# Bias products moved to the head of an expert sum, and an output stage that begins with the first quarter's copy

**Trace summary.** How to read it: one execution, slowest core, us unless ns; L and a number is a source line. 1 busy time by engine, 2 the same in 40 slices (tenths; PEclk the granted TensorE clock), 3 DMA queues, 4 the chain that set the end, 5 groups by cost and what they waited for, 6 DMA issues and landing times.

```text
span 2759.1 us, 27636 instructions
## 1 busy us (share of the span) xinstructions
PE 2117.5 (77%) x7712; PEld 1252.4 (45%) x7713; DVE 1807.6 (66%) x2350; ACT 535.5 (19%) x985; POOL 1840.4 (67%) x1853
## 2 busy tenths in 40 slices
PE   6716778777778778787758888888877888788888
PEld 6703444444444444444424544444544544445334
DVE  7755666666766666666646666666666676667226
ACT  7950111111111111111101222112222221222210
POOL 3156777777777777777667777777777777776000
PEclk9997998999998999999868999999999999999899
DMA  9498999999999999999879999999999999998838
GB/s 330 155 412 284 322 318 327 318 320 323 323 328 328 328 324 324 324 320 318 281 262 323 371 344 339 339 345 343 342 344 341 343 340 341 334 339 315 265 106 327
DMA packets 237825, 876.71 MB, mean 318 GB/s; under 512 B 63260, under 2 KB 64044, under 8 KB 237756
## 3 DMA queue, kind: packets, MB, share of 16 engines
q0 software_dynamic: 143808, 671.74, 69.1%
q1 hardware_dynamic: 66132, 162.17, 16.1%
q10 hardware_dynamic: 27836, 42.21, 4.2%
HBM read 826.10 MB, written 82.00 MB: 329 GB/s over the span
## 4 chain that ended last, share of the span: by engine, by line
DMA 30%; POOL 26%; PE 16%; issue 16%; DVE 8%; ACT 4%; POOLq 0%; DVEq 0%; ACTq 0%; SPq 0%
DMA rows<-table_layer,gidx 27%; POOL rows L664 25%; PE work L1365 5%; DVE acc L1122 5%; PE left L1391 3%; PE left L1440 2%; DMA table_layer<-xstage 2%; ACT logits L729 1%; ACT xsT L718 1%; DVE agg L1122 1%; PE acc L1489 1%; PE fixed L1489 1%; DVE agg L1167 1%; PE left L1489 1%; PE work L1377 1%
## 5 line engine op out<-in xcount | busy, mean ns | idle before, releaser
L664 POOL DMA_INDIRECT rows<-table_layer,gidx x1764 | 1761.6, 999 | 537.9 <-issue 460.4
L1122 DVE TENSOR_TENSOR acc<-acc,rows 128x768 f32<-128x768 f32 x1176 | 1134.3, 965 | 705.9 <-DMA rows<-table_layer,gidx 651.6
L1391 PE MATMUL left<-rows,hot 128*128 128x384 f32 x1960 | 861.9, 569 | 447.0 <-DMA rows<-table_layer,gidx 439.9
L1365 PE MATMUL work<-WT,aggT 128*128 128x384 f32 x2352 | 799.7, 498 | 39.7 <-DVE row_idx L1059 38.2
L1391 PEld LDWEIGHTS left<-rows,hot 128*128 128x128 f32 x1960 | 374.1, 212 | 790.9 <-DMA rows<-table_layer,gidx 619.9
L1365 PEld LDWEIGHTS work<-WT,aggT 128*128 128x128 f32 x2352 | 455.2, 195 | 384.0 <-DVE row_idx L1059 71.5
L788 ACT ACTIVATE acc<-rows 128x768 f32<-128x768 f32 x98 | 79.8, 814 | 674.7 <-DVE agg L1167 593.7
L818 ACT ACTIVATE aggT<-fixed 128x768 f32<-128x768 f32 x98 | 79.5, 811 | 503.3 <-PE fixed L1341 503.3
L805 ACT ACTIVATE xsT<-fixed 128x768 f32<-128x768 f32 x49 | 39.7, 811 | 458.0 <-PE fixed L1352 458.0
L798 ACT ACTIVATE ynext<-hid,dinv 128x768 f32<-128x768 f32 x49 | 45.8, 934 | 342.8 <-DVE hid L1137 342.8
L1167 DVE TENSOR_TENSOR agg<-left,agg 128x768 f32<-128x768 f32 x98 | 93.9, 958 | 8.8
(11 more groups left out here) (307 smaller groups left out, 1251.8 us busy)
## 6 DMA issues: line engine op xcount, KB each, us to landing
self_row<-table_layer SPq DMA_DIRECT2D x98, 384.0 KB, 6.6
rows<-table_layer,gidx POOLq DMA_INDIRECT x1764, 5.7
xstage<-in_x SPq DMA_DIRECT2D x67, 384.0 KB, 8.7
xs<-in_x SPq DMA_DIRECT2D x58, 384.0 KB, 7.5
xnew<-xs SPq DMA_DIRECT2D x49, 384.0 KB, 5.2
table_layer<-ynext SPq DMA_DIRECT2D x48, 384.0 KB, 5.1
table_layer<-xstage ACTq DMA_DIRECT2D x40, 384.0 KB, 11.6
xstage<-xnew SPq DMA_DIRECT2D x21, 384.0 KB, 5.5
```

Of the source, the lines that this page charges most:

```text
L664: pool.indirect_dma_start(rows[:, slot, :], None, table[l][0:ROWS, :], bass.IndirectOffsetOnAxis(ap=gidx[:, k % 2, slot:slot + 1], axis=0) ...
L1122: dve.tensor_tensor(acc[:, :, 0:H] if n < OWN - 1 else halves(agg[:, :]), acc[:, :, 0:H], halves(row), ALU.add).then_inc(S["added"], 1)
L1365: m = pe.matmul(work[:, h, 0:H], aggT[:, kc, :], WT[l][:, kc, h * H:(h + 1) * H], start=kc == 0, stop=kc == KC - 1)
L1391: m = pe.matmul(left[:, h, 0:H], hot[:, b, c, :], rows[:, slot, h * H:(h + 1) * H], start=c == 0, stop=c == LEFT - 1)
```

**Starting point.**

| what | value |
|---|---|
| median of 3 runs | 2765.11 us (2760.42 to 2767.28) |
| the profiled execution's own time | 2760.88 us |
| its span | 2759.1 us |
| PE busy | 2117.5 us, 77% |
| DVE busy | 1807.6 us, 66% |
| POOL busy | 1840.4 us, 67% |
| ACT busy | 535.5 us, 19% |
| mean granted TensorE clock | 0.923 |

**Computes.**

```python
sp = l2_normalize(slot_params, axis=1) * scale
logits = einsum('bmd,dnp->bmnp', Xn, sp)
D = softmax(logits, axis=1)
C = softmax(logits.reshape(b, m, n * p), axis=2).reshape(b, m, n, p)
X_tilde = einsum('bmd,bmnp->bnpd', Xn, D)
H = gelu(einsum('bnpd,ndh->bnph', X_tilde, W_down) + b_down[None, :, None, :])
Y_tilde = einsum('bnph,nhd->bnpd', H, W_up) + b_up[None, :, None, :]
Y = einsum('bnpd,bmnp->bmd', Y_tilde, C)          # then x = x + Y
```

**Change tried.** The two bias products (one for each half of the 768 columns) open the sum in `acc` instead of closing it, and stand ahead of the wait for gelu. The output stage no longer waits for all four quarter copies: tile 0 waits for the first, tile 1 for the second, tile 2 for the fourth. The three PSUM pairs are taken in the order `fixed`, `left`, `acc` instead of `acc`, `fixed`, `left`.

```diff
-        accs = [acc, fixed, left]
+        accs = [fixed, left, acc]
...
             pe.transpose(tp[0:HID, 0, 0:SLOTS], agg[0:SLOTS, 0:HID], ident[0:SLOTS, 0:SLOTS]).then_inc(F["turned"], 1)
+            for h in range(2):
+                pe.matmul(acc[:, h, 0:H], sel[:, :, :].rearrange("p c q -> p (c q)"),
+                          bup[:, h * H:(h + 1) * H], start=True, stop=False)
             pe.wait_ge(F["gelu_done"], 1)
             for n in range(EXPERTS):
                 for h in range(2):
-                    pe.matmul(acc[:, h, 0:H], hid_lhs[:, n, :], wup[:, n, h * H:(h + 1) * H], start=n == 0, stop=False)
-            for h in range(2):
-                m = pe.matmul(acc[:, h, 0:H], sel[:, :, :].rearrange("p c q -> p (c q)"),
-                              bup[:, h * H:(h + 1) * H], start=False, stop=True)
+                    m = pe.matmul(acc[:, h, 0:H], hid_lhs[:, n, :], wup[:, n, h * H:(h + 1) * H],
+                                  start=False, stop=n == EXPERTS - 1)
             m.then_inc(F["up_done"], 1)
...
             turn_c(0)
-            pe.wait_ge(F["y_slots_ready"], 4)
             for g in range(QUADS):
                 if g + 1 < QUADS:
                     turn_c(g + 1)
                 pe.wait_ge(F["c_moved"], g + 1)
                 ts = range(4 * g, min(4 * g + 4, T))
                 for t in ts:
-                    if t >= 3:
+                    if t < 3:
+                        pe.wait_ge(F["y_slots_ready"], (1, 2, 4)[t])
+                    else:
                         pe.wait_ge(F["out_ready"], t - 2)
```

**Forecast.** In the last 96 us TensorE and the steps it waits for were taken to set the end. Gains of 0.6 + 2.8 + 1.2 us less some tenths made 4.1 us: 2761.0 us, range 2756.5 to 2765.5.

**Effect.** New time over old: 0.9982, so close to no change.

| what | before | after |
|---|---|---|
| median, timed side by side (20 runs each) | 2764.22 us (2760.42 to 2768.85) | 2759.39 us (2757.08 to 2761.28) |
| the profiled execution's own time | 2760.88 us | 2757.49 us |
| its span | 2759.1 us | 2755.8 us |
| mean granted TensorE clock | 0.923 | 0.931 |

The ratio is 0.9982, with a 95% interval of 0.9976 to 0.9987: 4.8 us faster, between 3.6 and 6.6 us. That is real and small, 0.17% of the kernel. The two profiled executions were faster than their kernels' medians, by 3.3 us before and 1.9 us after, so their difference is not the timed one.

What follows compares the result with a forecast made beforehand.

Steps and rivals of the forecast that it cites:

- Quarter copies: Ahead of the output: TensorE waits only for the first copy, three (2.8 us) run beside two tiles; gain 2.8 us.
- some tenths: Output stage: VectorE, still copying, adds the first tile late and takes back some tenths at most.
- The clock behind the wait: First output tile: 2.56 us against 1.29 later; with the clock up this gives about 1.2 us.
- with idle time of about 1 us the clock should stay up: TensorE ahead of the first output tile: so short an idle time keeps its clock up, about 1.2 us.
- Bias products: Ahead of the gelu wait: four passes cost 2.6 us, roughly 0.7 hidden; 36 passes begin about 0.65 us sooner; gain 0.6 us.
- the 4.95 us store wait should move forward with them: Output stage: the tiles start stores and reloads, so the 4.95 us store wait comes earlier too.
- The rival in the prediction: Tail: bias passes cost +0.4 us, store wait grows by all TensorE gains; about 2766 us; slower by over 0.3%: 0.03.

Runs made afterwards that it cites:

- the changed kernel's second profile: No edit: the changed kernel run again beside the kernel before, on another chip; 2759.88 us (11 runs), ratio 0.9988.

**Why the prediction was right, and where its terms were off.**

**The outcome.** The kernel became 4.8 us faster (2764.22 to 2759.39 us, 95% between 3.6 and 6.6 us); forecast were 4.1 us and 2761.0 us, inside a range of 2756.5 to 2765.5 us. The main cause is the output part. TensorE used to wait 3.63 us for the last of four copies and now waits 0.98 us for the first. In the profiled pair the fifth output tile starts 6.83 us after the end of the expert sum instead of 11.03 us. With this part alone the kernel took 2760.85 us against 2763.67 us (0.3 to 5.3 us less). The bias products moved alone gave no gain in time: 2765.41 us against 2763.67 us.

**Quarter copies: the output was to start 2.8 us earlier, as three of four copies would run beside it; right.** From the end of the sum to the first output product the time fell from 4.35 to 1.19 us, 3.16 us. Of these, 2.65 us are the shorter wait (3.63 to 0.98 us) and 0.47 us are a transposition of coefficients that no longer stands behind the wait, which the forecast had not counted. The third tile now waits a little for the last copy (1.42 us instead of 1.29), a cost of 0.13 us. The forecast also took off some tenths because VectorE, still copying, would add the first tile late; behind the third tile TensorE waited for no addition, so nothing of that shows.

**The clock behind the wait: with the shorter wait it was to stay up, for 1.2 us; right in the profiled pair, not in every profile.** The first two tiles went from 3.99 to 2.82 us, 1.17 us less, and were alike in the changed kernel's second profile. The idle time ahead of the output has to do with it: with ten filler passes in the old wait and nothing else changed, the first two tiles took 1.29 us each and the kernel 2761.15 us against 2763.67 us. But the step "with idle time of about 1 us the clock should stay up" is too strong. With the output part alone TensorE was idle for 0.83 us and still ran its first two tiles in 2.41 and 2.10 us. The clock stayed up in all three profiles that hold both parts and fell in the only one with the output part alone. Whether the place of the bias products has a share in that, or those executions happened to fall so, stays open.

**Bias products: ahead of gelu they were to fill an idle gap of 0.68 us and give 0.6 us; 0.85 us in their stage, for a reason that was partly wrong.** I took TensorE for slow where the four passes would stand, from a granted clock of 0.83, and priced them at 2.6 us. That 0.83 is a mean over 10 us. In the kernel before, the clock was 1.00 from 2662 to 2664 us, where the gap lies, and fell only among the expert products behind it (0.54 and 0.61 in the next two stretches of 2 us). In the changed kernel the four passes took 1.37 us. The 0.85 us are the gap that is gone (0.66 us in the chain), 0.13 us of cheaper bias products, and 0.05 us of the expert products. Over all eight traces the move is worth 0.85 to 0.91 us between stages at the same clock. In time it did not show by itself: moved alone, the products gave 2765.41 us against 2763.67 us (interval from 0.3 us faster to 4.7 us slower). The profile of that kernel has more of its tail at the lower clock, 1.64 us more in the expert stage than the changed kernel had (15.47 against 13.83 us) and 1.13 us more in the first two output tiles than the kernel before had (5.12 against 3.99 us). Its down products, on the other hand, were 0.26 us shorter. Whether the earlier products bring the slower stages about or those executions happened to fall so stays open. With filler in the wait the move gave 1.1 us less than before where filler without it gave 2.5 us less, in two groups of runs whose intervals overlap. Alone, the two parts gave 1.7 us more and 2.8 us less, and together 4.8 us less and, on another chip, 3.8 us less; the intervals are too wide to say whether they add.

**Stores: the step "the 4.95 us store wait should move forward with them" was the mis-sized one.** It counted nothing lost. In truth those 4.95 us were a transfer in the chain, of which TensorE stood still for only 0.87 us; afterwards it stood still twice for 1.26 us in all, and of 4.20 us won by the fifth tile 3.54 us reached the end. With the 16 loads of residual tiles left out of the changed kernel these waits vanished, the stage took 66.23 us instead of 68.02 us, and the time was 2757.52 us, against 2759.39 and 2759.88 us with the reloads. The rival in the prediction, that the store wait would take back all of TensorE's gain, had the mechanism right and the size wrong: 0.66 us.

**The sum by the traces:** 0.85 us of the bias stage, 4.20 us of the start of the output (3.16 + 1.17 - 0.13), less the 0.66 us lost behind it, make 4.4 us, against 4.1 us forecast and 4.8 us timed. That the forecast came so near is partly luck: the half microsecond that it took off for VectorE did not arise, and stood where the loss by stores and the third tile's wait belonged, 0.79 us in all. The profiled spans differ by only 3.3 us, since the down products, whose code is the same, took 1.40 us longer in that execution of the changed kernel. The granted clock around them was 0.83 over 20 us, and 0.91 before. The profiled execution of the kernel before was also a fast one, 3.3 us under its median: of eight profiles, of this kernel and six variants of it, it is the only one in which both the down products and the expert sum were at the faster of their two levels.

The Trainium skill, on the page "TensorE: Matmul & The Clock Gate", section "Part 1: The HAM clock gate", says that the number of matmuls at the lower clock is "run-variable" for one and the same kernel. The traces agree: the changed kernel's 24 down products took 10.92 us in one profile and 10.67 us in another, and the same products took 9.25 to 10.92 us over all eight profiles.

**What to carry to other kernels.**

When a set of copies gates a stage, let the first consumer wait for the first copy alone, and give it a buffer that the later copies do not read. By the code each edit needs the other: with the old order the first tile would overwrite `acc` while it is being copied, and with the old wait the new order changes nothing. No run took them apart. Price a transfer in the chain by the idle time of the engine that sets the pace (here 0.87 us) and not by the transfer's length (4.95 us), and expect that a stage which stores and reloads takes back some of a head start. Where an engine stops and starts several times, compare single profiles stage by stage, since one stage of unchanged code can move by more than the change is worth.

**What the runs showed of the hardware.**

Work of less than 100 us on TensorE with idle gaps of 0.7 to 3.8 us varied with its clock: the same expert stage by 1.64 to 1.70 us (granted clock 0.88 or 0.78 to 0.79), the same down products by 1.67 us (9.25 to 10.92, granted clock 0.85 to 0.72), the first two output tiles of unchanged code between 3.99 and 5.12 us. A stretch at the lower clock could also come when TensorE had been idle for only 0.83 us: in stretches of 2 us the granted clock was 1.00 up to the gap, 0.81 around the gap and the first tile's start, and 0.50 behind that. That added work can shorten a kernel was new to me: ten filler passes, 3.39 us of TensorE, and the median was 2.5 us lower (interval 0.3 to 5.3 us).
